# Up product of the second layer's experts with the weights stationary and the biases turned once

**Profiler page.** How to read it: one execution, slowest core, us unless ns; L and a number is a source line. 1 busy time by engine, 2 the same in 40 slices (tenths; PEclk the granted TensorE clock), 3 DMA queues, 4 the chain that set the end, 5 groups by cost and what they waited for, 6 DMA issues and landing times.

```text
span 1091.4 us, 19734 instructions
## 1 busy us (share of the span) xinstructions
PE 931.5 (85%) x6751; PEld 604.9 (55%) x6751; DVE 690.0 (63%) x1386; ACT 458.0 (42%) x685; POOL 368.3 (34%) x335
## 2 busy tenths in 40 slices
PE   3695799899999999999268885499787999999995
PEld 3452365565666566566245553267454777777773
DVE  6967466568568767965767765488774545454542
ACT  2323565533464333332247674377532333333331
POOL 5610122233333333332047775100031344334432
PEclk9765899999999999999779998599979999999998
DMA  7600311166366776661216754932133544454441
GB/s 251 201 1 1 75 58 54 61 185 203 112 187 195 203 198 211 190 181 43 97 59 207 222 185 122 221 86 90 58 97 98 132 120 119 123 135 120 118 115 20
DMA packets 71247, 140.56 MB, mean 129 GB/s; under 512 B 10819, under 2 KB 36600, under 8 KB 71155
## 3 DMA queue, kind: packets, MB, share of 16 engines
q1 hardware_dynamic: 56755, 115.70, 34.5%
q0 software_dynamic: 14400, 23.60, 10.4%
HBM read 122.36 MB, written 16.91 MB: 128 GB/s over the span
## 4 chain that ended last, share of the span: by engine, by line
PE 43%; issue 28%; POOL 12%; DVE 10%; DMA 4%; ACT 3%; POOLq 0%; SPq 0%; ACTq 0%; DVEq 0%
POOL h L668 12%; PE ps L1713 10%; PE ps L1714 10%; PE ps L1715 9%; PE ps L1708 4%; PE ps L1767 2%; PE ps L1970 2%; PE ps L1768 1%; DVE R L1479 1%; PE ps L2065 1%; PE ps L2063 1%; PE ps L2064 1%; DVE hT L1585 1%; DVE st L1041 1%; DMA R<-answers_by_choice 1%
## 5 line engine op out<-in xcount | busy, mean ns | idle before, releaser
L668 POOL TENSOR_TENSOR h<-h,R 128x512 f32<-128x512 f32 x96 | 127.5, 1328 | 334.5 <-ACT h L810 273.2
L1713 PE MATMUL ps<-R 128*128 128x512 f16 (+1 forms) x448 | 155.7, 360 | 23.7 <-DVE X L1100 9.4
L1714 PE MATMUL ps<-R 128*128 128x512 f16 (+1 forms) x448 | 155.6, 359 | 0.0
L1715 PE MATMUL ps<-R 128*128 128x512 f16 (+1 forms) x448 | 155.4, 359 | 0.0
L1246 DVE TENSOR_TENSOR h<-ps,h 128x512 f32<-128x512 f32 x96 | 66.2, 690 | 119.3 <-POOL h L668 119.0
L816 ACT ACTIVATE hT<-h 128x512 f16<-128x512 f32 x96 | 60.4, 630 | 177.4 <-DVE h L1246 171.5
L994 ACT ACTIVATE h<-h 128x1024 f32<-128x1024 f32 x39 | 41.2, 1057 | 175.1 <-DVE h L1686 175.1
L720 POOL DMA_INDIRECT out_tokens<-ybuf,token x39 | 61.8, 1585 | 153.6 <-DVE ybuf L1676 147.4
L1713 PE MATMUL ps<-R,hT 128*128 x390 | 106.4, 273 | 2.0 <-DVE h L1542 1.1
L1713 PE MATMUL ps<-R,xcur 128*128 x234 | 89.8, 384 | 21.0 <-issue 16.0
L1841 PE MATMUL ps<-R,hT 128*128 128x256 f16 x384 | 104.7, 273 | 2.5 <-DVE hT L1250 2.5
(11 more groups left out here) (327 smaller groups left out, 1988.8 us busy)
## 6 DMA issues: line engine op xcount, KB each, us to landing
R<-weights_by_expert SPq DMA_DIRECT2D x192, 128.0 KB, 3.6
R<-in_w SPq DMA_DIRECT2D x46, 512.0 KB, 3.9
spare<-in_w SPq DMA_DIRECT2D x42, 512.0 KB, 4.2
X<-in_b SPq DMA_DIRECT2D x39, 512.0 KB, 3.9
R<-in_wgu SPq DMA_DIRECT2D x32, 192.0 KB, 5.5
R<-in_wd SPq DMA_DIRECT2D x8, 384.0 KB, 5.4
X<-answers_by_choice POOLq DMA_DIRECT2D x6, 512.0 KB, 10.7
X<-in_x SPq DMA_DIRECT2D x4, 512.0 KB, 6.1
```

The source lines that it names most:

```text
L668: pool.tensor_tensor(s_gate[:, b], s_gate[:, b], combs[:, n % RING], ALU.mult).then_inc(m_comb, 1)
L1713: nc.tensor.matmul(out, a_hi, w_hi, start=start, stop=False)
L1714: nc.tensor.matmul(out, a_hi, w_lo, start=False, stop=False)
L1715: return nc.tensor.matmul(out, a_lo, w_hi, start=False, stop=stop)
```

**Timings so far.**

| what | value |
|---|---|
| time, median of 3 runs | 1094.7 us (1093.26 to 1097.23) |
| the profiled execution's own time | 1093.14 us |
| its span in the trace | 1091.4 us |
| PE, DVE, ACT, POOL busy, share of the span | 85%, 63%, 42%, 34% |
| L1708, fp32 transposes of the units, in the last 291 us | 312, busy 40.7 us |
| L1686, bias add on 128x1024 | 39, mean 1284 ns |
| L576, bias load | 39 of 512 KB, 3.9 us to landing |

**Computes.**

```python
logits = jnp.einsum('btd,ed->bte', x, w_router)
probs = jax.nn.softmax(logits, axis=-1)
vals, idx = jax.lax.top_k(probs, 2)
gates = jnp.sum(jax.nn.one_hot(idx, 8) * vals[..., None], axis=-2)
hs = gelu(einsum('btd,fd->btf', x, Ws1) + bs1)          # shared expert, 1024 units
acc = einsum('btf,df->btd', hs, Ws2) + bs2
h = gelu(einsum('btd,efd->btef', x, W1) + b1)           # 8 experts, 1024 units each
y = einsum('btef,edf->bted', h, W2) + b2
acc = acc + einsum('bted,bte->btd', y, gates)
return SCALE * acc
```

**Modification.** The up product takes 128 units of the weights as the stationary operand and moves the tile's 128 tokens past them, eight times, so that the units come out on the partitions as the down product wants them. The transposes of the units are gone, and the high and low halves are made from SBUF. The bias is now one number for each partition and group of 128 units: all eight experts' biases are loaded once as rows of 1024, turned by TensorE in eight small transposes during the shared expert, and kept in `bias_T`; VectorE reads the expert's number and broadcasts that expert's column over the tokens. The bias loads of each tile are gone. VectorE makes the low half of tile t before it goes on to tile t+1.

```diff
@@ -231,6 +231,7 @@
         conv_own = fn2.rearrange("p b i c -> p (b i) c")
 
         st = sb("st", [P, TILES, 6])
+        bias_T = st[:].rearrange("p t s -> p (t s)")[:, 0:E1 * HCD].rearrange("p (e j) -> p e j", e=E1)
         mean = sb("mean", [P, TILES])
         var = sb("var", [P, TILES])
         length = var
@@ -248,7 +249,7 @@
         rows32 = (rows32_a, rows32_a, rows32_b)
         flat_hT = hT[:].rearrange("p b j n -> p (b j n)")
         ybuf = sb("ybuf", [P, 2, C])
-        bias_rows = X[:].rearrange("p t c -> p (t c)")[:, 0:2 * FD].rearrange("p (b n) -> p b n", b=2)
+        bias_rows = X[:].rearrange("p t c -> p (t c)")[0:E1, 0:FD]
 
         def row_buffers(words):
             return words.bitcast(F16).rearrange("p (b v c) -> p b v c", v=2, c=C)
@@ -403,7 +404,8 @@
         x3_ok = sem("x3_ok"); y_second = sem("y_second"); learn_hot = sem("learn_hot")
         s_gate_ok = sem("s_gate_ok"); s_h = sem("s_h"); s_high = sem("s_high"); s_low = sem("s_low"); s_dn = sem("s_dn"); x4_ok = sem("x4_ok")
         out_stored = sem("out_stored")
-        bias_in = [sem(f"bias_in{b}") for b in range(2)]
+        bias_in = sem("bias_in")
+        bias_back = sem("bias_back")
 
         def row_tile(m):
 
...
@@ -994,19 +985,17 @@
                 nc.scalar.activation(h[:, b, :], h[:, b, :], ACT.Gelu_apprx_tanh).then_inc(g_h, 1)
 
             def wide_hi(t):
-                act.wait_ge(g_hT, SLOT_TILES + t + 1)
+                act.wait_ge(g_h, SLOT_TILES + t + 1)
                 if t >= 2:
                     act.wait_ge(g_down, SLOT_TILES + t - 1)
                 elif t == 0:
                     act.wait_ge(s_dn, SHARED_STEPS)
-                nc.scalar.activation(hT16[:, t % 2, 0], ps[:, 5:7, :].rearrange("p b (j n) -> p (b j) n", n=P), ACT.Copy,
+                nc.scalar.activation(hT16[:, t % 2, 0], h[:, t % 2, :].rearrange("p (j n) -> p j n", n=P), ACT.Copy,
                                      scale=scale[:, 0, 2:3]).then_inc(g_high, 1)
 
             for t in range(SLOT_TILES):
                 gelu_wide(t)
-                if t:
-                    wide_hi(t - 1)
-            wide_hi(SLOT_TILES - 1)
+                wide_hi(t)
 
 
         @block.vector
@@ -1652,6 +1641,8 @@
                     seats(1, 3)
                 if m == 28:
                     slot_tokens(1)
+                    dve.wait_ge(bias_back, 1)
+                    link(nc.vector.tensor_copy(bias_T, ps[:, 2, 256:256 + HCD * E1].rearrange("p (j e) -> p e j", j=HCD)))
                     slot_lists(1)
                 if m % HCD == 2 and m > HCD:
                     shared_sums(m // HCD - 1)
@@ -1666,7 +1657,7 @@
 
             def wide_lo(t):
                 dve.wait_ge(g_high, SLOT_TILES + t + 1)
-                nc.vector.scalar_tensor_tensor(out=hT16[:, t % 2, 1], in0=ps[:, 5:7, :].rearrange("p b (j n) -> p (b j) n", n=P),
+                nc.vector.scalar_tensor_tensor(out=hT16[:, t % 2, 1], in0=h[:, t % 2, :].rearrange("p (j n) -> p j n", n=P),
                                                scalar=scale[:, 0, 2:3], in1=hT16[:, t % 2, 0], op0=ALU.mult, op1=ALU.subtract).then_inc(g_low, 1)
 
             def wide_answers(t):
@@ -1677,25 +1668,25 @@
 
             def wide_bias(t):
                 b = t % 2
+                e = dve.value_load(tmap[0:1, t:t + 1], min_val=0, max_val=E1 - 1)
                 dve.wait_ge(g_up, SLOT_TILES + t + 1)
-                dve.wait_ge(bias_in[b], 16 * (t // 2 + 1))
                 if t >= 2:
-                    dve.wait_ge(g_hT, SLOT_TILES + t - 1)
+                    dve.wait_ge(g_low, SLOT_TILES + t - 1)
                 elif t == 0:
                     dve.wait_ge(s_gate_ok, SHARED_STEPS)
-                nc.vector.scalar_tensor_tensor(out=h[:, b, :], in0=ps[:, 2 * b:2 * b + 2, :].rearrange("p j n -> p (j n)"), scalar=unscale[:, 0:1],
-                                               in1=bias_rows[:, b], op0=ALU.mult, op1=ALU.add).then_inc(g_act, 1)
-
+                nc.vector.scalar_tensor_tensor(out=h[:, b, :].rearrange("p (j n) -> p j n", n=P), in0=ps[:, 2 * b:2 * b + 2, :].rearrange("p b (j n) -> p (b j) n", n=P),
+                                               scalar=unscale[:, 0:1], in1=at(bias_T, e).unsqueeze(2).broadcast_to((P, HCD, P)),
+                                               op0=ALU.mult, op1=ALU.add).then_inc(g_act, 1)
+
+            dve.wait_ge(r_done[1], 1)
             wide_rows(0)
             for t in range(SLOT_TILES):
                 wide_bias(t)
                 if t + 1 < SLOT_TILES:
                     wide_rows(t + 1)
-                if t:
-                    wide_lo(t - 1)
                 if t >= 2:
                     wide_answers(t - 2)
-            wide_lo(SLOT_TILES - 1)
+                wide_lo(t)
             wide_answers(SLOT_TILES - 2)
             wide_answers(SLOT_TILES - 1)
 
@@ -2084,6 +2075,10 @@
                     rank(1)
                 if m == 27:
                     learn_slots(1)
+                    pe.wait_ge(bias_in, 16)
+                    for j in range(HCD):
+                        ins = nc.tensor.transpose(ps[:, 2, 256 + j * E1:256 + (j + 1) * E1], bias_rows[:, j * P:(j + 1) * P], ident[0:E1, 0:E1])
+                    ins.then_inc(bias_back, 1)
             shared_down(SHARED_STEPS - 2)
             shared_down(SHARED_STEPS - 1)
 
@@ -2105,24 +2100,19 @@
                     pe.wait_ge(learnt_out, 2)
                 e = expert(t)
                 w = at(w1[:, 1:NE], e)
-                for half in range(2):
-                    cols = slice(512 * half, 512 * half + 512)
+                for j in range(HCD):
+                    out = ps[:, 2 * b + j // 4, j % 4 * P:(j % 4 + 1) * P]
+                    units = slice(j * P, (j + 1) * P)
                     for k in range(KC):
-                        ins = parts(ps[:, 2 * b + half, :], x16T[:, b, 0, k, :], x16T[:, b, 1, k, :], w[:, 0, k, cols], w[:, 1, k, cols], k == 0, k == KC - 1)
+                        ins = parts(out, w[:, 0, k, units], w[:, 1, k, units], x16T[:, b, 0, k, :], x16T[:, b, 1, k, :], k == 0, k == KC - 1)
                 ins.then_inc(g_up, 1)
-
-            def wide_units_T(t):
-                pe.wait_ge(g_h, SLOT_TILES + t + 1)
-                if t:
-                    pe.wait_ge(g_low, SLOT_TILES + t)
-                else:
-                    pe.wait_ge(x4_ok, 2 * LOTS)
-                transposed(5, h[:, t % 2], HCD).then_inc(g_hT, 1)
 
             def wide_down(t):
                 pe.wait_ge(g_low, SLOT_TILES + t + 1)
                 if t:
                     pe.wait_ge(g_y, SLOT_TILES + t)
+                else:
+                    pe.wait_ge(x4_ok, 2 * LOTS)
                 e = expert(t)
                 w = at(w2, e)
                 nc.tensor.matmul(ps[:, 7, 0:C], at(pick[0:96], e), bias3[0:96, FD:FD + C], start=True, stop=False)
@@ -2137,11 +2127,8 @@
                 wide_up(t)
                 if t + 1 < SLOT_TILES:
                     wide_T(t + 1)
-                if t >= 1:
-                    wide_units_T(t - 1)
                 if t >= 2:
                     wide_down(t - 2)
-            wide_units_T(SLOT_TILES - 1)
             wide_down(SLOT_TILES - 2)
             wide_down(SLOT_TILES - 1)
 
```

More of the change, by code:

```diff
@@ L567, in _ @@
                 if m % HCD == 3 and m > HCD:
-                    if m // HCD == LOTS - 1:
-                        sp.wait_ge(out_stored, 32)
+                    if m // HCD == 2:
+                        sp.wait_ge(out_stored, 16)
+                        sp.dma_start(bias_rows, b1_d[0:E1]).then_inc(bias_in, 16)
                     out_store(m // HCD - 1)
[L571 to L580, removed]
             out_store(LOTS - 1)
-            for t in range(2, SLOT_TILES):
-                bias_load(t)
             sp.wait_ge(added, 16 * SLOT_TILES)
```

**Estimate beforehand.** VectorE's ring with an unhidden register read, 5.65 us a tile, was taken as the bound, just over TensorE's 5.59; 39 x (6.42 - 5.65) = 30 us saved gave 1065 us, range 1056 to 1086.

**Outcome.** The edit cost 5.9% of the run time.

The kernel became slower: 1159.8 us (median of 4 runs, 1157.6 to 1160.4) against 1094.6 us, a ratio of 1.0589 with a 95% interval of 1.0565 to 1.0613. The forecast was 1065 us.

What follows compares the result with a forecast made beforehand.

Steps and rivals of the forecast that it cites:

- the eight fp32 transposes of the units go: TensorE in the second layer's sparse part: dropping these saves 0.88 us a tile, at best 34 us over 39 tiles.
- the 48 weight loads hide: TensorE's up product: 48 loads instead of 12 run under matmuls with unchanged columns; 0.05 us a tile charged.
- the four transposes of the fetched rows: TensorE's 128-column fp16 matmuls with own loads, 0.055 us each, used as cost model: 48 of them 2.64 us.
- VectorE's new order closes a ring: Low half precedes the next tile's bias: loop through bias, gelu, high and low half, about 5.65 us with unhidden read.
- a register read of 0.8 us: VectorE reading the expert's number before each bias, sized from a TensorE read; if not hidden, lengthens the ring.
- the forecast's own terms: Bias 1.28, gelu 1.06, high half 1.10, low half 1.28 and three 0.04 us steps between engines: 4.84 us.
- the DMA queues weren't binding: Bias loads leave the DMA queues, which were said not to limit the kernel; no saving counted for their steady load.
- The way in which it could end slower: TensorE's sequencer can't feed 48 load-matmul pairs with 32 register addresses: 6.8 us a tile, about 1110 us; slower 0.10.

**Why the prediction was wrong.**

**What happened.** The kernel took 1159.8 us where 1065 us was forecast. The main cause is TensorE's instruction stream. Each new weight address that contains the expert's number is made by an instruction of its own in that stream (46 ns by its record, 0.11 to 0.12 us from one weight load to the next when one stands between them, 0.01 to 0.02 us when none does). The old up product had 8 of them beside 12 matmuls of 0.22 us, the new one has 32 beside 48 matmuls of 0.055 us. With the 32 taken away by fixing the expert, and all 48 matmuls and loads left, the kernel took 1066.2 us and a tile 5.72 us; with them it takes 1159.8 us and 8.16 us.

**Step: the eight fp32 transposes of the units go, 0.88 us a tile, 34 us at best.** Right. With the up product alone put back to its old form, the kernel took 1060.9 us, beside 1092.0 us for the kernel before on the same chip, and the tile fell from 6.43 to 5.55 us, by 0.88.

**Step: the 48 weight loads hide, so the up product costs about the 2.64 us that its columns cost before; 0.05 us a tile was charged.** This is the step that failed. The loads themselves nearly hide: with constant addresses each pair of load and matmul took 0.055 us, the figure that the forecast had read from the four transposes of the fetched rows, and the tile was 5.72 us beside 5.55 us with the old form. But those transposes have constant addresses and were no model for loads from a chosen expert, whose 24 additional address instructions a tile had no term in the sum. In the change the up product took 4.19 us, 1.6 us more than its columns cost. With the low weights alone taken from a fixed expert, 16 of the 32 address instructions less, the kernel took 1080.0 us. With only two different addresses in an up product, still out of a register, it took 1068.6 us, so it is the making of a new address that costs.

**What the step pulled along.** TensorE reads the expert's number twice a tile, for the up and the down product. Each read takes a load of 0.30 us, register work of 0.15 us and a range check of 0.02 us, and with the steps between them and the next address about 0.8 us pass (955.7 to 956.48 in one tile). In the kernel before both were hidden: the stream had got ahead during the long matmuls. After the new up product it is behind, and it stays behind for the whole tile: the down product's matmuls run from 956.48 to 959.41, but the next read of the expert's number starts only at 958.8. So 0.49 us stood open before the down product and 0.21 us before the next up product. With one of the two reads left out the kernel took 1134.5 us, 25 us less, without any change to the matmuls. The tile adds up as 4.19 (up) + 0.87 (transposes, 0.49 of it the gap) + 2.93 (down) + 0.21 (gap) = 8.20 us in the tile from 951.42 to 959.62. The Trainium skill, "Advanced Engine Details and Errata", section "Sequencer and Instruction Queues", says that the sequencer pushes engine instructions into a queue and executes control instructions in its own code, and that other engine instructions can be read and queued meanwhile. The trace agrees that the address instructions are run apart from the matmuls, as 46 ns records of their own; of an overlap the up product shows nothing, as each load behind such a record starts 0.11 to 0.12 us after the load before it.

**Step: VectorE's new order closes a ring (bias, gelu, high half, low half, then the next bias) of about 5.65 us, with a register read of 0.8 us not hidden.** Not so. With the old form of the up product the tile was 5.55 us, TensorE's own sum. VectorE's read ran under the 1.28 us of the low half, and its bias add then waited 0.17 us for TensorE. Without the read the forecast's own terms give 4.84 us, so the ring didn't bind.

**Step: the DMA queues weren't binding.** Right: without the bias loads, and with the old form of the up product, the tile gained the 0.88 us of the transposes and nothing more.

**The way in which it could end slower.** The forecast named this very mechanism, with 30 ns for a pair, 60 ns for an address and 0.8 us for a read, a tile of 6.8 us and about 1110 us, and gave slower a chance of 0.10. The mechanism was right, and so were the reads, at 0.8 us each. Too small were the pairs and addresses: by those prices they take 5.2 us a tile, and measured they took about 6.6 us, 4.2 of it for the up product, 0.1 for the transposes of the rows (955.61 to 955.7) and 2.3 for the down product (956.48 to 958.8). Nothing measured bore the 60 ns or the low chance: the address instructions, 46 ns each and two to every three matmuls, stood in the trace before, and so did the places where they cost nothing, all behind matmuls of 0.109 us or longer.

**What to carry to other kernels.**

Before matmuls with a register-made address are made shorter and more numerous, count the new addresses as well as the columns: at two new addresses for three matmuls this stream sustained one matmul in 0.087 us, enough to hide behind 256 columns (0.109 us each) and not behind 128 (0.055 us). At one new address for three matmuls it kept up with 128 columns, 0.055 us from load to load. A stream that is ahead also hides register reads, and once it falls behind they all come into the open, so look for "issue" gaps and for the spacing of the load starts, since PE's busy share was still 92% from 880 to 1000 us. When a piece of work is costed by a look-alike in the same trace, check that the look-alike is addressed in the same way.

**What the runs showed of the hardware that was not expected.**

- A register operation recorded as 46 ns separates two weight loads by 0.11 to 0.12 us, more than twice its record.
- Taking away 16 of the 32 address instructions saved 2.06 us a tile, 0.13 us for each; taking away the other 16 as well saved only 0.38 us more, 0.02 us for each. The first figure holds the gaps that closed at the register reads; in the up product alone it was 4.19 - 2.64 = 1.55 us, 0.10 us for each.
- About every fourth group of three products in the new up product took 0.28 to 0.42 us instead of 0.25 (880 to 1000 us). No run here tells why.
- VectorE's queue reads a register from SBUF (0.31 us, then 0.19 and 0.02 us) while the engine works on the instruction before.
